# Two convolution tiles moved to VectorE, a longer warm-up, an early root table and shared first norms, ahead of the first scan

## The diff under test

Convolution tiles 1 and 2 of chunk 0 leave TensorE's prelude; VectorE computes each with four instructions on `raw`, and ScalarE applies Silu to them behind tile 0. `WARM` goes from 16 to 26. A Sqrt of one column stands ahead of the tap tiles in ScalarE's queue. Of the norms of the first four token tiles, 1 and 3 go to VectorE, 0 and 2 stay on ScalarE. The tap tiles are built at other places of ScalarE's queue: two ahead of the norms, the third behind them, the last behind the first transposes.

```diff
--- before.py
+++ after.py
@@ -98,7 +98,7 @@
 
 def prelude_units():
 
-    return ([("xt", 0, 0, k) for k in range(KD)] + [("xm", 0, m) for m in range(MI)] + [("cv", 0, m) for m in range(MI)]
+    return ([("xt", 0, 0, k) for k in range(KD)] + [("xm", 0, m) for m in range(MI)] + [("cv", 0, m) for m in range(MI) if m not in CONV_BY_V]
             + [("xd", 0)] + [("dl", 0, m) for m in range(MI)] + [("bias", 0)])
 
 
@@ -115,7 +115,9 @@
 DECAY_BANKS = (2, 3, 4, 5)
 SIDE_BANKS = (6, 7)
 W_SLOTS = 6
-WARM = 16
+WARM = 26
+CONV_BY_V = (1, 2)
+NORM_BY_V = (1, 3)
 POOL_STATES = (0, 3, 6, 9, 12)
 
 
@@ -1002,6 +1004,7 @@
         offset_done = sem("offset_done")
         norm_done = sem("norm_done")
         pad_done = sem("pad_done")
+        conv_step = sem("conv_step")
         tail_done = sem("tail_done")
         raw_done = sem("raw_done")
         xm_silu = sem("xm_silu")
@@ -1714,7 +1717,9 @@
                 if m == MI - 1:
                     last.then_inc(setup_a, 1)
 
-            for m in range(MI - 1):
+            act.wait_ge(consts_set, 2)
+            f(late_bias[:, 0:1], eps, ACT.Sqrt)
+            for m in range(2):
                 set_taps(m)
 
             def norm_tile(b, t):
@@ -1839,17 +1844,21 @@
                 else:
                     drain(task)
 
-            act.wait_ge(consts_set, 2)
             task_of(("root", 0, 0))
             for t in range(TC):
-                norm_tile(0, t)
-            set_taps(MI - 1)
+                if t not in NORM_BY_V:
+                    norm_tile(0, t)
+            set_taps(2)
             for unit in prelude_units():
                 drain(unit)
                 if unit[0] == "cv":
                     m = unit[2]
                     drained(act, L0_PLAN, unit, "a")
                     f(xm[0][:, m, :], xm[0][:, m, :], ACT.Silu).then_inc(xm_silu, 1)
+                    if m == 0:
+                        for n, own in enumerate(CONV_BY_V):
+                            act.wait_ge(conv_step, NCONV * (n + 1))
+                            f(xm[0][:, own, :], xm[0][:, own, :], ACT.Silu).then_inc(xm_silu, 1)
                     if m == MI - 1:
                         f(late_bias[:, 0:1], eps, ACT.Softplus)
                 elif unit == ("xm", 0, MI - 1):
@@ -1858,6 +1867,7 @@
                     f(neg_a[:, :], neg_a[:, :], ACT.Copy, scale=-1.0).then_inc(setup_a, 1)
                 elif unit == ("xt", 0, 0, KD - 1):
                     task_of(("root", 0, 1))
+                    set_taps(MI - 1)
                 elif unit[0] == "dl" and unit[2] % MD == MD - 1:
                     task_of(("soft_pair", 0, unit[2] // MD))
             act.wait_ge(setup_a, 3)
@@ -2067,6 +2077,12 @@
                     row_task(("stats", 0, t))
                 for kind in ("spreads", "scale"):
                     row_task((kind, 0, part))
+                if part == 0:
+                    dve.wait_ge(scale_done, 1)
+                    dve.wait_ge(offset_done, 1)
+                    for t in NORM_BY_V:
+                        V.tensor_scalar(x_row0[:, t, :], x_row0[:, t, :], ln_rstd[:, t:t + 1], ln_shift[:, t:t + 1], ALU.mult,
+                                        ALU.add).then_inc(norm_done, 1)
 
             dve.wait_ge(params_more_in, 16)
             times = param("ew")[0:FR, 0:FCH]
@@ -2074,6 +2090,17 @@
             link("v", V.tensor_reduce(times, param("sumpq")[0:FR, :].rearrange("p (c h) -> p c h", c=FCH), AX_X, ALU.max))
             link("v", V.tensor_scalar(times, times, param("decay")[0:FR, :], None, ALU.mult))
             V.tensor_scalar(param("sumpq")[0:FR, 0:H], param("sumpq")[0:FR, 0:H], 1.0, None, ALU.min).then_inc(setup_v, 1)
+
+            dve.wait_ge(pad_done, 1)
+            for n, m in enumerate(CONV_BY_V):
+                drained(dve, L0_PLAN, ("xm", 0, m), "a")
+                tap = [param("convw")[:, m * NCONV + k:m * NCONV + k + 1] for k in range(NCONV)]
+                V.tensor_scalar(xm[0][:, m, :], raw[:, m, 0:HALF], tap[0], param("convb")[:, m:m + 1], ALU.mult, ALU.add)\
+                    .then_inc(conv_step, 1)
+                for k in range(1, NCONV):
+                    dve.wait_ge(conv_step, NCONV * n + k)
+                    V.scalar_tensor_tensor(xm[0][:, m, :], raw[:, m, k:k + HALF], tap[k], xm[0][:, m, :], ALU.mult, ALU.add)\
+                        .then_inc(conv_step, 1)
 
             def weigh(k):
                 j, e, n, d = k // STEPS, k // (NS * MD) % ND, k // MD % NS, k % MD
```

## What the kernel has to compute

```python
# x: (8, 1024, 256) f32; layer 0 (a selective scan block and an MLP, plus experts), then layer 1 (attention, MLP)
xn = layernorm(x)                                   # no weights
xz = xn @ in_proj_w.T                               # 256 -> 2 * 512
xm, res = split(xz, 2)
conv = conv1d(xm, conv_w, causal, depthwise, 4 taps)
xm = silu(conv + conv_b)
dt, Bm, Cm = split(xm @ x_proj_w.T, [64, 80])
delta = softplus(dt @ dt_proj_w.T + dt_proj_b)
y = selective_scan(xm, delta, -exp(A_log), Bm, Cm)  # h = exp(delta * A) * h + delta * B * u, 16 states
x = x + block_0(y * silu(res), ...) + experts(xn, ...)
x = x + attention_1(layernorm(x)) + mlp_1(layernorm(x))
```

## The kernel as it stood

| | |
|---|---|
| time, median of 3 runs | 3708.39 us (3705.8 to 3709.55) |
| the profiled execution | 3712.95 us, span 3711.2 us |
| busy share | PE 96%, DVE 84%, ACT 72%, POOL 62% |
| the 4 x 4 convolution products in the prelude (two PE records each) | 23.07 to 36.98 us |
| `xd` products in the prelude | 36.81 to 40.41 us |
| first pair of softplus, ACT | 43.88 to 44.94 us |
| first `du`, POOL | 45.02 us |
| first scan, DVE | 50.02 us |
| 160 to 1860 us, busy of 1700 us | PE 1631.54, DVE 1613.73, POOL 1602.63, ACT 1395.47 us |
| initial loads, issue to landing | `w_l` first part 6.2 us, second 10.6, `w_up` 12.6, `w_down` 14.4, `mix` 16.7 us |

### One profiled run, no edit

How to read it: one execution, slowest core, us unless ns; L and a number is a source line. 1 busy time by engine, 2 the same in 40 slices (tenths; PEclk the granted TensorE clock), 3 DMA queues, 4 the chain that set the end, 5 groups by cost and what they waited for, 6 DMA issues and landing times.

```text
span 3711.2 us, 63758 instructions
## 1 busy us (share of the span) xinstructions
PE 3545.9 (96%) x20578; PEld 2371.7 (64%) x20578; DVE 3105.8 (84%) x5827; ACT 2681.1 (72%) x4174; POOL 2286.7 (62%) x1799
## 2 busy tenths in 40 slices
PE   8999999999999999999897999999999999999998
PEld 4666666666666665666664766666666666767665
DVE  4788999999999999999957697786968778696873
ACT  7768878888888888888635667576675757667565
POOL 4787989999999999999914152331514233251421
PEclk9999999999999999999997999999999999999998
DMA  4445545455555555555523223232412323241230
GB/s 172 139 149 167 164 149 183 154 176 171 177 162 160 182 160 178 168 175 161 185 78 95 62 67 88 70 119 62 127 54 67 96 70 119 62 127 46 75 85 21
DMA packets 253342, 456.90 MB, mean 123 GB/s; under 512 B 26116, under 2 KB 80852, under 8 KB 250196
## 3 DMA queue, kind: packets, MB, share of 16 engines
q1 hardware_dynamic: 253012, 452.82, 39.5%
HBM read 381.07 MB, written 69.21 MB: 121 GB/s over the span
## 4 chain that ended last, share of the span: by engine, by line
PE 31%; DVE 12%; issue 4%; ACT 2%; POOL 1%; DMA 1%; SPq 0%; DVEq 0%; POOLq 0%; ACTq 0%
PE ps L1689 6%; PE ps L1576 4%; PE ps L1681 4%; PE ps L1557 3%; PE ps L1539 3%; DVE ps L2131 2%; DVE smax L2134 2%; PE ps L1610 2%; PE ps L1616 2%; PE ps L1621 1%; PE ps L1584 1%; ACT exps L1706 1%; DVE lines L2221 1%; PE ps L1624 1%; DMA g<-in_weights 1%
## 5 line engine op out<-in xcount | busy, mean ns | idle before, releaser
L2371 POOL TENSOR_TENSOR drive<-du,b_wide 128x1024 f32<-128x1024 f32 x512 | 1198.8, 2367 | 33.4 <-DVE ps L2108 24.5
L1706 ACT ACTIVATE ps<-delta,neg_a 128x512 f32<-128x512 f32 x1024 | 682.6, 685 | 145.4 <-DVE heavy L2086 109.1
L1706 ACT ACTIVATE exps<-ps 128x1024 f32<-128x1024 f32 (+1 forms) x640 | 598.7, 938 | 217.8 <-PE ps L1557 213.2
L2405 POOL TENSOR_SCALAR_AFFINE_SELECT exps<-exps 128x256 f32<-128x256 f32 x512 | 210.0, 424 | 798.0 <-ACT exps L1706 797.9
L2131 DVE CUSTOM_DVE_ANT_0 ps<-ps,later 128x512 f32<-128x512 f32 (+3 forms) x1024 | 474.6, 518 | 68.5 <-PE ps L1539 66.8
L1491 PEld LDWEIGHTS ps<-p_all,heavy 128*128 128x128 f32 x3072 | 352.9, 141 | 175.3 <-issue 84.1
L2086 DVE TENSOR_TENSOR heavy<-c_wide,ps 128x512 f32<-128x512 f32 x704 | 449.3, 674 | 11.8 <-issue 8.1
L2108 DVE TENSOR_TENSOR_SCAN ps<-ps,carry,drive 128x512 f32<-128x512 f32 x352 | 434.7, 1274 | 16.7 <-ACT ps L1706 15.3
L1491 PE MATMUL ps<-p_all,heavy 128*128 128x128 f32 x3072 | 413.7, 276 | 35.9 <-DVE heavy L2086 23.3
L2108 DVE TENSOR_TENSOR_SCAN ps<-ps,drive 128x512 f32<-128x512 f32 x352 | 413.2, 1213 | 31.9 <-ACT ps L1706 25.2
L2353 POOL TENSOR_TENSOR held<-held,c_wide 128x1024 f32<-128x1024 f32 x160 | 377.4, 2359 | 44.7 <-DVE held L2108 37.2
(11 more groups left out here) (219 smaller groups left out, 7151.4 us busy)
## 6 DMA issues: line engine op xcount, KB each, us to landing
b_wide<-bc_dram SPq DMA_DIRECT2D x512, 256.0 KB, 3.6
c_wide<-bc_dram SPq DMA_DIRECT2D x512, 256.0 KB, 3.6
stacks<-parts SPq DMA_DIRECT2D x192, 256.0 KB, 2.6
qs<-stacks SPq DMA_DIRECT2D x128, 192.0 KB
ks<-stacks SPq DMA_DIRECT2D x128, 192.0 KB, 4.3
x_row<-in_x SPq DMA_DIRECT2D x14, 1024.0 KB, 8.1
resid<-mix SPq DMA_DIRECT2D x9, 1024.0 KB, 5.4
x_row<-resid SPq DMA_DIRECT2D x9, 1024.0 KB, 5.5
```

Source lines behind the costliest of these rows:

```text
L1706: return nc.scalar.activation(out_, in_, func, **kw)
L2371: G.tensor_tensor(drive[:, g % DRIVE_SLOTS, :, :], du[:, e, :, :], wide(b_wide[:, g % B_SLOTS, :], MD), ALU.mult).then_inc(driven, 1)
```

## On the chip

The kernel needs nearly the same time, 0.25% less.

| | before | after |
|---|---|---|
| time, median of 10 runs | 3707.86 us (3704.52 to 3712.59) | 3699.09 us (3696.31 to 3701.55) |
| ratio | | 0.9975, 95% interval 0.9966 to 0.9984 |
| span of the profiled execution | 3711.2 us | 3694.6 us |
| first scan | 50.02 us | 40.18 us |

The kernel is faster by 8.8 us by the medians, 9.3 us by the ratio (0.0025 x 3707.86), with an interval of 5.9 to 12.6 us. The forecast was 3698.2 us, faster.

The account below looks back on a forecast made before the run. The prediction took TensorE, unbroken from projection to the end of the second projection, as the start-up chain's longest link. 6.9 + 3.4 = 10.3 us, nearly all kept: 3708.4 - 10.2 = 3698.2 us, range 3695.0 to 3702.5.

Parts of the forecast that it names:

- Two convolution tiles are worth 6.9 us: TensorE's convolution ahead of the first scan: two of four tiles leave, 16 records of 0.43 us each, 6.9 us.
- VectorE finishes in time: Moved convolution tiles: four instructions at 0.67 us, 2.7 us a tile, done by about 23 us, before ScalarE's first Silu near 25.4.
- The sum of 10.3 us ahead of the first scan: Whole stretch before the first scan: 6.9 us from the convolution tiles plus 3.4 us from what comes before, 10.3 us.
- The norms end near 9.5 us and not at 11.75: Norms before the transposes: root's table load, 1.28 us, moves under the input load, two norms go to VectorE; end near 9.5 us.
- Transposes start where the warm-up ends, near 11.0 us: TensorE's start: 20 more warm-up records at 0.107 us end near 11.0 us, transposes start there, 0.8 us gained.
- The longer warm-up keeps the clock by closing the 2.91 us gap: TensorE before the transposes: without the idle gap, full clock; projection starts near 12.9 us, takes 6.9 us, not 8.67.
- The shift reaches the end: Behind the first scan: task order unchanged, loads land in time, so nearly all of 10.3 us, 10.2 us, reaches the end.
- A lower granted clock, the strongest way to no gain: TensorE over the whole kernel: granted clock lower by 0.003 over 3546 busy us gives 10 us back, 3708 us.

## Afterwards

### Why the prediction was right, and where one of its reasons was not

**The main cause.** TensorE's unbroken stretch ahead of the first scan became shorter. With only the two convolution tiles moved to VectorE, and warm-up and norms left as they were, the first scan came 6.72 us earlier (43.30 against 50.02 us) and the kernel took 0.9981 of its time (0.9971 to 0.9990), 7.0 us. With all the rest of the change but those tiles (warm-up of 26, early root table, norms on two engines, taps at their new places) the first scan came 3.04 us earlier. The time of that kernel was 0.9994 of the old one (0.9984 to 1.0003), which doesn't tell it from no change. The two shifts make 9.76 us, all edits together 9.84 us, and the kernel became 9.3 us faster by the ratio (5.9 to 12.6).

**Two convolution tiles are worth 6.9 us: right.** The convolution went from 13.91 to 7.03 us, 6.88 us less.

**VectorE finishes in time: right, its price a little low.** The prediction took 0.67 us for each of four instructions from the nearest operation of the same width. The one that multiplies and adds a second tensor took 0.75 us, the first 0.55 us, a tile 2.9 us and not 2.7. Both tiles were ready at 23.1 us, 2.4 us before ScalarE could apply Silu to any tile, so VectorE's price didn't enter the sum. The fourth Silu ended at 28.45 us, and the second projection kept its 3.60 us.

**The sum of 10.3 us ahead of the first scan: 9.84 us came.** The second projection started 10.02 us earlier (26.79 against 36.81 us); the projection had been put at 6.9 us and took 7.11. Up to the first `du` on GpSimd all 10.02 us were kept (35.00 against 45.02 us). Behind it the first `drive` waited 0.44 us for the load of `b_wide`, and 0.27 us before, and this took the other 0.18 us.

**The norms end near 9.5 us and not at 11.75: right.** They ended by 9.2 us, 2.6 us earlier than before. These are the rows of the kernel before:

```profile
7.28 0.20 ACT L1706 ACTIVATE ln_minus<-ln_mv 128x4 f32<-128x4 f32 x1 [0.79 <-issue]
...
8.79 0.30 ACT L1706 ACTIVATE ln_rstd<-ln_mv,const 128x4 f32<-128x4 f32 x1
...
9.68 2.07 ACT L1706 ACTIVATE x_row<-x_row,ln_shift,ln_rstd 128x256 f32<-128x256 f32 x4 [0.59 <-POOL ln_shift L2329]
```

The early root table alone shortened ScalarE's step: between the starts of the two small instructions of the root lay 1.51 us (7.28 and 8.79), and now 0.11 us (7.11 and 7.22). The Trainium skill, "ScalarE: Activation LUTs", What ACT_TABLE_LOAD costs, states about 1.28 us for the load and about 1.38 us more for a drain, some 2.7 us for each switch. The load's 1.28 us agrees; the drain is not seen at this place, where the switch cost 1.40 us, and the measurement decides.

**Transposes start where the warm-up ends, near 11.0 us: right, but this is a cost.** They started at 11.11 us. The prediction counted 0.8 us gained. It had the norms ready at 9.5 us and the transposes at 11.0, and gave no price for the wait between them. With the whole change and a warm-up of 16 they started at 9.21 us, and the first scan came at 38.71 us instead of 40.18. With all four tiles on TensorE and the early norms, the shorter warm-up gave 45.38 us instead of 46.98.

**The longer warm-up keeps the clock by closing the 2.91 us gap: this step failed as a reason, though its 1.6 us came.** The projection did run at the full clock, 7.11 us and not 8.67. But the longer warm-up alone, on the kernel before, left it at 8.80 us: the granted clock was 0.56 of full from 14 to 17 us, half clock (1.2 GHz) for most of it, although the gap ahead of the transposes had shrunk from 2.91 to 0.57 us. That kernel gained 0.35 us at the first scan. The early norms alone, with the warm-up of 16, gave a projection of 7.10 us, and the first scan 4.64 us earlier. In all three profiles with the late norms the clock was at half in part of the projection, and in all five with the early norms it was full there. So the clock and the earlier start came with the early norms, and the longer warm-up beside them cost 1.5 to 1.6 us at the first scan. The sum came out because the prediction took the clock as full, whatever the reason, and the start as late as the warm-up made it; that the number came out although the longer warm-up was not what brought the clock is luck.

**Why the clock falls there or stays is not settled.** TensorE idled 0.57 and 1.13 us around the transposes in the kernel with the longer warm-up alone, and the clock fell; it idled 0.66 and 1.13 us in the kernel with the early norms alone, and the clock stayed. In the change with a warm-up of 16 it stayed through the projection and fell to half at about 32 us, in products that other kernels ran at full clock behind the same waits. Each is one profile. The Trainium skill, "TensorE: Matmul & The Clock Gate", Part 1, states that the chip judges activity on a rhythm that doesn't start with the kernel, so that the moment of a change differs from run to run of one kernel. The traces fit that: the same 32 records of warm-up took 5.54, 6.01, 6.08 and 6.29 us in four kernels.

**The shift reaches the end: right, as far as it can be resolved.** The change's 9.84 us at the first scan were 9.91 us at a load in layer 0 and 10.94 us at the first load of layer 1. Delaying the changed kernel by 70 more warm-up products moved its first scan by 15.55 us, layer 1's first load by 15.05 us and the median by 14.4 us. In the seven changed kernels' profiles, the shift against the kernel before at layer 1's first load differed from that at the first scan by 0.5 to 1.6 us, in some upwards and in some downwards, so a slack of that size is not excluded. The two profiles' spans differ by 16.6 us, more than the shift; 5.7 us of that fell in layer 1. From its first load to the end, the eight kernels' profiles, whose code is the same there, took between 1921.1 and 1931.7 us (before 3711.2 - 1779.47 = 1931.7, after 3694.6 - 1768.53 = 1926.1).

**A lower granted clock, the strongest way to no gain: it didn't come, and a small part of the gain can be its opposite.** The mean granted clock over the whole span was 0.9884 in the mean of ten runs of the change, and 0.9869 in the mean of 32 runs of the kernel before that were taken beside the experiments. Within each of six kernels (76 runs), a run with a clock lower by 0.001 was about 2.1 us longer on average, less than the 3.5 us that the prediction's price of 10 us for 0.003 makes of it. About 0.0009 of the 0.0015, as an estimate, is the slow stretch ahead of the first scan that the change removed (granted clock 0.82, 0.50 and 0.55 in the three windows of 3 us from 9 to 18 us). The other 0.0006 would be worth some 1 us of the 9.3 us, as an estimate from these runs.

### What to carry to other kernels

In a start-up chain that one engine fills without a break, work taken from that engine counts in full while the receiving engine is idle and finishes before its consumer asks; its price then hardly matters, but its deadline does. Filler that warms an engine sits in that engine's queue: when the work that it waits for comes earlier, shorten the filler, and look for the idle time that has vanished before the first real instruction. Measure a shift of some microseconds at a milestone of the trace, here the first scan, since the runs of a kernel of 3.7 ms scatter by as much.

### What was not expected of the hardware

- The granted clock of the profile does not show the slow beginning. In the kernel before, TensorE ran 14 records of 128 columns in the stretch of 3 to 6 us, one in 0.21 us, with the clock given as 1.00. In the kernel with a warm-up of 96 it ran 30 such records in 3 us from 9 us on, also at 1.00. The first row is of the kernel before, the other of the one with the warm-up of 96:

```profile
3.00:6.00 3.00, 3.00 (x14) 3.00 (x15) 0.67 (x3) 3.00 (x11) 0.00 (x0) 1.00 0.99 371
...
9.00:12.00 3.00, 3.00 (x30) 3.00 (x29) 1.78 (x8) 1.24 (x5) 0.00 (x0) 1.00 1.03 428
```

- A clock that falls can cost little: in the change with the short warm-up it stood at half from 32 to 38 us, `delta`'s eight records took 5.12 us and not 3.85, and the first scan still came 1.47 us earlier than in the change, of 1.90 us gained at the transposes. Each number is from one profile.
